# VectorE's order in the closing stage: the third chunk's normalisation and scales ahead of a reciprocal, the fifth chunk's scales ahead of the sixth chunk's statistics

### What is the reference?

```python
x = L0_attn_x
x = _layernorm(x + _L0_attn_ref(x, ...), axis=-1)
x = _layernorm(x + _L0_ffn_ref(x, ...), axis=-1)

# in _L0_ffn_ref, on blocks of 32 features
amax = jnp.max(jnp.abs(xb), axis=-1, keepdims=True)
e = jnp.floor(jnp.log2(jnp.maximum(amax, TINY)))
scale = jnp.where(amax > 0, jnp.exp2(e - 2.0), 1.0)
scale = scale * jnp.exp2(range_scale * jnp.tanh(beta * delta))
xs = xb / scale
q = jnp.sign(xs) * _fp4_round(jnp.clip(jnp.abs(xs), 0.0, FP4_MAX))
y = scale * (xs + jax.lax.stop_gradient(q - xs))
...
return jnp.einsum('bsd,od->bso', x_q, w_q) + bias
```

### What does the change do?

Three calls of VectorE's list are moved; no instruction is added, removed or altered. `normalised(2)` (four operations of 128 x 256) and `scales(2)` (a block maximum, four small operations and a product of 128 x 1024) go ahead of `z_reciprocal(dve, 2)`. `scales(4)` goes ahead of `moments(0, 5)`, which takes the statistics of chunk 5 from PSUM.

```diff
                     scales(1)
                     steps(1)
                     rounds(1)
+                    normalised(2)
+                    scales(2)
                     z_reciprocal(dve, 2)
-                    normalised(2)
                     moments(0, 3)
-                    scales(2)
                     steps(2)
                     rounds(2)
                     moments(0, 4)
@@ -1279,8 +1279,8 @@
                     scales(3)
                     steps(3)
                     rounds(3)
+                    scales(4)
                     moments(0, 5)
-                    scales(4)
                     steps(4)
                     lift(4)
                     scale_shift(0, 5)
```

### What does the profiler show before the change?

One profiled execution on the slowest core, in us unless ns is written; L12 is line 12 of the kernel. 1 busy time (PEld: TensorE's weight loads), 2 busy tenths in 40 slices (PEclk: granted clock), 3 DMA queues, 4 the chain that ended last, 5 costly groups with the idle time before them and its releaser, 6 DMA issues.

```text
span 1649.8 us, 34655 instructions
## 1 busy us (share of the span) xinstructions
PE 1606.0 (97%) x13867; PEld 720.1 (44%) x13872; DVE 1528.8 (93%) x1616; ACT 1311.7 (80%) x2375; POOL 448.0 (27%) x1189
## 2 busy tenths in 40 slices
PE   8999999999999999999999999999999999999986
PEld 7677664333333333333333333333333343433466
DVE  5689988999999999999999999999999999988887
ACT  2877737888888888888888888888888877778645
POOL 4132246222222222222222222322232222322110
PEclk9999999999999999999999999999999999999999
DMA  3375537000700060015002400331152001010312
GB/s 114 95 177 149 146 94 124 8 9 9 86 8 8 17 78 8 10 28 72 9 9 34 64 8 9 46 52 54 39 59 36 8 8 38 18 39 12 124 60 90
DMA packets 55386, 84.80 MB, mean 51 GB/s; under 512 B 14524, under 2 KB 25404, under 8 KB 53852
## 3 DMA queue, kind: packets, MB, share of 16 engines
q1 hardware_dynamic: 53368, 82.49, 24.3%
q10 hardware_dynamic: 1856, 0.09, 0.1%
HBM read 51.36 MB, written 30.67 MB: 50 GB/s over the span
## 4 chain that ended last, share of the span: by engine, by line
PE 68%; DVE 12%; ACT 2%; issue 2%; POOL 1%; ACTq 0%; DVEq 0%; POOLq 0%
PE ps L935 30%; PE ps L922 23%; PE ps L227 12%; DVE mx L242 8%; PE ps L881 1%; ACT e L1070 1%; ACT ev L1059 1%; DVE stats L1171 1%; PE ps L879 1%; DVE work L1219 0%; DVE small L1214 0%; PE ps L878 0%; DVE work L1227 0%; POOL mn L253 0%; PE ps L988 0%
## 5 line engine op out<-in xcount | busy, mean ns | idle before, releaser
L242 DVE TENSOR_REDUCE mx<-ps 128x2 f32<-128x1024 f32 x1024 | 1240.8, 1224 | 43.2 <-PE ps L227 28.7
L1070 ACT ACTIVATE e<-ps 128x512 f32<-128x512 f32 x2048 | 1109.6, 596 | 205.2 <-PE ps L922 164.7
L935 PE MATMUL ps<-e,v_grp 128*32 128x256 f32 x8192 | 655.0, 391 | 6.1 <-ACT ev L1059 6.1
L922 PE MATMUL ps<-q,k 52*128 52x512 f32 x2048 | 523.5, 498 | 0.4 <-PEq L361 0.4
L227 PE MATMUL ps<-k,q 50*128 50x512 f32 x2048 | 414.1, 398 | 6.3 <-DVE mx L242 6.1
L253 POOL TENSOR_SCALAR mn<-mx 128x1 f32<-128x1 f32 x512 | 180.6, 359 | 844.8 <-DVE mx L242 844.7
L922 PEld LDWEIGHTS ps<-q,k 52*128 52x128 f32 x2048 | 198.6, 183 | 423.8 <-ACT e L1070 384.7
L935 PEld LDWEIGHTS ps<-e,v_grp 128*32 128x32 f32 x8192 | 161.7, 108 | 379.0 <-issue 203.9
L227 PEld LDWEIGHTS ps<-k,q 50*128 50x128 f32 x2048 | 196.5, 187 | 19.2 <-DVE mx L242 11.0
L256 POOL TENSOR_SCALAR nm<-mn,mx 128x1 f32<-128x1 f32 x512 | 142.0, 290 | 25.2
L691 PE MATMUL ps<-x_p,m_p 128*128 128x512 f32 x576 | 143.6, 404 | 0.0
(11 more groups left out here) (140 smaller groups left out, 621.4 us busy)
## 6 DMA issues: line engine op xcount, KB each, us to landing
k<-k_parts SPq DMA_DIRECT2D x42, 256.0 KB
q<-q_parts SPq DMA_DIRECT2D x84, 128.0 KB
k_parts<-k_sp SPq DMA_DIRECT2D x16, 512.0 KB, 4.8
q_parts<-q_sp SPq DMA_DIRECT2D x16, 512.0 KB, 4.2
att<-ev SPq DMA_DIRECT2D x32, 256.0 KB
x_c<-in_x_t SPq DMA_DIRECT2D x8, 514.0 KB, 5.8
tau_r<-tau_rows SPq DMA_DIRECT2D x16, 256.0 KB
q<-nm_rows SPq DMA_DIRECT2D x256, 2.0 KB
```

The lines of the kernel that those rows point to most:

```text
L242: nc.vector.tensor_reduce(mx[:, j % 2, :, jh, qt, kc], ps[:, b0:b0 + 2, :], AX.X, ALU.max).then_inc(s_free, 1)
L922: nc.tensor.matmul(ps[:, st_bank(n), :], k_set[r, g % 2, jh, kt * P:(kt + 1) * P], q_set[r, g % 2, i % NQ, jh, :], start=True, stop=True). ...
L935: last = nc.tensor.matmul(ps[32 * h:32 * (h + 1), 0, PVW * part:PVW * (part + 1)], v_grp[:, kt, h, :], e[:, x % E_BUFS, h * CH + PVW * par ...
L1070: nc.scalar.activation(e[:, x % E_BUFS, h * CH:(h + 1) * CH], ps[:, st_bank(n), :], ACT.Exp).then_inc(e_ready, 1)
```

### How fast was the old version?

| | |
|---|---|
| device time, median of 3 (lowest to highest) | 1649.64 us (1649.64 to 1655.33) |
| the profiled execution, its own time | 1651.6 us, span 1649.8 us |
| busy: TensorE, VectorE, ScalarE, GpSimd | 97%, 93%, 80%, 27% of the span |
| VectorE busy from 1533.10 to 1540.30 us | 0.55 of 7.20 us |
| VectorE busy from 1562.80 to 1579.00 us | 12.03 of 16.20 us |
| TensorE busy, and granted clock, from 1579.00 to 1604.00 us | 17.91 of 25.00 us, clock 0.86 |
| TensorE busy, and granted clock, from 1604.00 to 1650.00 us | 33.08 of 46.00 us, clock 0.94 |
| GpSimd's product of a chunk (line 1349), 8 of them | 2.36 us shortest, 3.07 us longest |
| the chain that ended last | TensorE 68%, VectorE 12%, ScalarE 2% of the span |

### What did the forecast say?

The prediction took TensorE to set the pace up to 1579 us and almost only VectorE behind it. The terms -2.95 + 0.4 gave about -2.5 us, so 1647.1 us, between 1644.8 and 1650.4.

### Faster or slower?

New time over old: 0.9974, so close to no change.

| | kernel before | changed kernel |
|---|---|---|
| device time, median of 12 (lowest to highest) | 1650.09 us (1646.03 to 1656.88) | 1647.50 us (1643.98 to 1650.93) |
| ratio to the kernel before, 95% interval | | 0.9974 (0.9961 to 0.9986) |
| span of the profiled execution | 1649.8 us | 1645.9 us |

The medians differ by 2.6 us; the ratio stands for 4.3 us, from 2.3 to 6.4 us.

What follows compares the result with a forecast made beforehand.

Steps and rivals of the forecast that it cites:

- The second move pays, but ScalarE's root caps it: Closing stage: scales(4), 3.57 us, leaves the path; the reciprocal must await ScalarE's root ending at 1584.06 us, gaining 2.95 us.
- The first move fills a wait of 6.65 us for a DMA and is worth nothing by itself: VectorE's DMA wait takes about 5.0 us of work; the gain ends at chunk 5's projection, finished at 1578.95 us anyway.
- The first move costs 0.4 us: Its 128x1024 product crosses the start of GpSimd's product of chunk 4, delaying TensorE and all behind it by 0.4 us.
- The sum: Whole kernel: 2.95 us gained by the second move less 0.4 us for the first, about -2.5 us or -0.15%.
- What follows depends on VectorE and shifts along: Behind the reciprocal at 1587.05 us, now starting near 1584.1 us, the rest moves earlier with the 2.95 us gain.

### Why was the prediction right, and the term in it that was not?

The measured time, 1647.5 us, is 2.6 us under the 1650.09 us of the kernel before (ratio 0.9974, interval 0.9961 to 0.9986). The forecast was 2.5 us less. The main cause is the second of the two moves: the scales of the fifth chunk now fill a stretch in which VectorE had waited for TensorE's projection of the sixth. In all three traces with both moves and in the one with the second move alone, 5.21 to 5.22 us pass from the statistics of the sixth chunk to the reciprocal behind its root; in the four traces without that move it is 8.10 to 8.12 us. Those 2.9 us arrive at the end of the span, since from there to the last chunk the chain of waits is mostly VectorE's own work (with about 6 us of ScalarE and TensorE in it in the kernel before, from 1598.2 to 1604.2 us). The first move, the normalisation and scales of the third chunk ahead of a reciprocal that waits for a DMA, gave nothing that shows at the end.

- **The second move pays, but ScalarE's root caps it: 2.95 us and not 3.57 us.** Right. The work moved off the path was 3.57 us, the gain 2.88 us, and VectorE now waits 0.74 us for the root. ScalarE reaches that root only after copying out the last attention output and two transposed blocks and after a table load of 1.28 us, with no idle time between. With the second move alone the kernel took 1650.5 us against 1653.3 us, ratio 0.9976 (0.9956 to 0.9995).
- **The first move fills a wait of 6.65 us for a DMA and is worth nothing by itself, since VectorE waits for the sixth chunk's projection anyway.** Right in its effect. With it alone the ratio was 0.9994 (0.9976 to 1.0013); VectorE's wait for the DMA fell to 1.36 us, and in return it waited 4.80 us for the projection of the fifth chunk and 6.59 instead of 3.76 us for that of the sixth. Most of the lead was lost one chunk sooner than the prediction said, and a new one of 2.83 us came up behind it. Of that, 2.04 us came from VectorE's quantised write of the third chunk, which now ran ahead of GpSimd's product of the sixth and took 1.22 instead of 3.27 us. So the first move does leave a margin for the second: the wait that the fifth chunk's scales (3.57 us) have to fit into was 3.41 to 3.76 us in the three traces without either move, with the second move alone 0.28 us of waiting was left, and with both 2.96 to 2.98 us. No trace shows the scales running over.
- **The first move costs 0.4 us, as its product runs across the start of GpSimd's product of the fifth chunk.** The collision exists, but it is no fixed charge. GpSimd's product took 2.89, 2.99 and 3.18 us where it began under VectorE's product, 0.5 to 0.8 us more than the 2.35 to 2.37 us elsewhere. In the fourth trace with the first move the data landed late, VectorE's product was all but over and GpSimd's took 2.36 us. The sum took the landing time of one trace's data for a constant. Without the first move TensorE waited 0.48, 1.03, 1.31 and 1.44 us in front of that chunk, as the data happened to land; with it 1.04, 1.05, 1.06 and 1.13 us. That the means are 1.07 us for both does not show that the move is free: GpSimd's product began 0.3 to 1.2 us ahead of TensorE's last pair without it and 0.6 to 1.5 us with it, so the earlier data hid the collision. These loads are issued before the first moved instruction starts, so the earlier landing is taken for chance; four traces of each do not prove it.
- **What follows depends on VectorE and shifts along.** Incomplete. VectorE's quantised write of the sixth chunk starts 13.07 us after the reciprocal that releases the last chunk's loads, in both kernels, since the change moves the two together. GpSimd's product of the last chunk starts 12.7 to 13.7 us after that same reciprocal. So it is a race: where GpSimd starts first the write takes 3.27 us instead of 1.23 us, and the end comes 2.04 us later. It did so in one of two profiled executions of each kernel, and with the first move alone. With GpSimd's product cut to 8 of its 512 columns the write took 1.23 us although GpSimd again began first. The collision also happens without the change and fails to happen with it; how often in each, two traces of each kernel do not tell.
- **The size of the total.** With 2.04 us taken off where the write was held, the stretch from TensorE's last attention pair before the fifth chunk's projection to the end is 108.7 to 109.2 us with the second move and 111.2 to 112.1 us without: 2.9 us between the means. The timed ratios, 0.9974 for both moves and 0.9976 for the second alone, have that in their intervals; their middles stand for about 4 us. That last microsecond is not explained, and with single times of the changed kernel 7 us apart and of the kernel before 11 us it is not more than the intervals allow. With GpSimd's last product cut in both kernels the medians were only 0.7 us apart (1649.17 us with both moves, 1649.85 us without), while their traces differ by 3.2 us. So it is the traces that carry the 2.9 us, and that forecast and medians meet within 0.1 us is luck in part. Whether the first move adds or takes a few tenths stays open too.

The Trainium skill, SBUF — State Buffer, section SBUF: two separate sides, says that a VectorE instruction with two SBUF inputs and a GpSimd instruction that reads SBUF exclude each other, and that the one that starts first has the shared ports for all of its instruction while the other stands still. The traces agree in both directions, to within 0.2 us: GpSimd's product, started 0.76 us before VectorE's product ended, grew by 0.62 us; VectorE's write, started 0.34 us after GpSimd's product of 2.54 us had begun and so 2.20 us before its end, grew by 2.04 us.

### What carries over to other kernels?

Work moved into a wait pays only up to the next wait for an engine that the move did not speed up: follow the gained time through every later wait, and cap it with whatever else the next instruction needs. When two profiles of nearly equal kernels are compared, count distances from a common instruction just ahead of the change, since 3.5 of the 3.9 us between the two profiled spans here (1649.8 and 1645.9 us) lay before it. Before a collision or its absence is charged to a change, look at the margin: here loads that landed a few tenths of a microsecond earlier or later decided over 2 us, and earlier data hid a collision of 0.5 to 0.8 us in the mean of TensorE's waits.

### What did the runs show that was not expected?

A change's cost can be hidden or shown by when a DMA lands. The same 1.5 MB of loads for the last chunk (four of 128 KB and two of 256 KB, which GpSimd's product waits for, and one of 512 KB) brought GpSimd's product from 12.7 to 13.7 us behind the reciprocal that releases them, though SyncE had issued the last of them 5.2 to 5.3 us behind it every time. That spread of 1 us turned into 2.04 us at the end of the program, as a product of 1.23 us on VectorE had to stand behind 2.5 us of GpSimd.
